# Three scheduling constants of an attention and mixture-of-experts kernel

### What is the reference?

```python
x = x + layernorm(attention(layernorm(x)))      # x: 4 x 1024 x 128, 16 heads of 8, relative position bias
x = x + layernorm(experts(layernorm(x)))        # 64 experts, 8 per token, capacity 128 rows, F = 64

def attention(x):
    q, k, v = split(layer_norm_affine(x) @ w_qkv + b_qkv)
    attn = softmax(q @ k.T * scale + bias, axis=-1)     # the row maximum is subtracted inside
    return (attn @ v) @ w_out + b_out

def experts(x):
    topk_idx, topk_w = route(x)                         # best 4 of 8 groups, then best 8 experts
    xe = zeros.at[sorted_e, pos].set(x[order // K], mode='drop')     # table: one row per expert slot
    ye = (silu(xe @ w1.T) * (xe @ w3.T)) @ w2.T
    out = segment_sum(ye[sorted_e, pos] * w, flat_t)    # 8 results per token
    return out + silu(x @ shared_gate.T) * (x @ shared_up.T) @ shared_down.T
```

### What does the change do?

The row maxima run at most 24 slots ahead of the steps instead of 26. Of the 60 scatters left after the last step, 10 instead of 12 stand ahead of the first inverse of the last chunk; 4 stand between the two inverses as before, and the last part of the older chunk, now 14 instead of 12, behind the second. All 8 banks that `add_shared` fills ahead of the last pieces are filled before TensorE waits for the last result scatters, instead of 5 before and 3 after.

```diff
-LEAD, FIRST_LEAD = 26, 20
+LEAD, FIRST_LEAD = 24, 20
-SHARED_EARLY = 5
+SHARED_EARLY = 8
-LEFT_RUNS = (12, 4)
+LEFT_RUNS = (10, 4)
```

### What does the profiler show before the change?

One profiled execution on the slowest core, in us unless ns is written; L12 is line 12 of the kernel. 1 busy time (PEld: TensorE's weight loads), 2 busy tenths in 40 slices (PEclk: granted clock), 3 DMA queues, 4 the chain that ended last, 5 costly groups with the idle time before them and its releaser, 6 DMA issues. The chain is left out here.

```text
span 1065.0 us, 16492 instructions
## 1 busy us (share of the span) xinstructions
PE 879.2 (83%) x5088; PEld 277.3 (26%) x5158; DVE 811.9 (76%) x1366; ACT 686.8 (64%) x1384; POOL 560.0 (53%) x730
## 2 busy tenths in 40 slices
PE   6647999999999999999999999999998434566285
PEld 3311222222222222222222222222222222454132
DVE  5797889889998988999998898999871271332067
ACT  5724777787787778778778877977887221254013
POOL 6880120112454745655464565556558777277635
PEclk9866999999999999999999999999999776686588
DMA  4894323111323332123323112100024000530296
GB/s 131 265 267 88 86 63 110 27 42 39 74 75 124 117 100 43 43 51 92 115 86 96 41 41 52 41 7 7 16 84 164 15 2 3 161 101 23 89 392 250
DMA packets 113279, 96.37 MB, mean 90 GB/s; under 512 B 54046, under 2 KB 89152, under 8 KB 111782
## 3 DMA queue, kind: packets, MB, share of 16 engines
q1 hardware_dynamic: 95798, 88.11, 27.8%
q0 software_dynamic: 14336, 4.25, 1.9%
q10 hardware_dynamic: 3056, 2.94, 1.2%
HBM read 49.36 MB, written 65.24 MB: 108 GB/s over the span
## 5 line engine op out<-in xcount | busy, mean ns | idle before, releaser
L1552 ACT ACTIVATE probs<-st_bank 128x512 f32<-128x512 f32 x1024 | 540.2, 601 | 168.9 <-PE st_bank L1648 161.1
L318 DVE TENSOR_REDUCE half_max<-s_pair 128x2 f32<-128x1024 f32 x512 | 604.9, 1214 | 57.4 <-PE s_pair L307 54.4
L1422 POOL DMA_INDIRECT table<-rows,keys_i x256 | 257.3, 1005 | 128.2 <-issue 69.6
L1648 PE MATMUL st_bank<-q_stack,k_stacks 98*128 98x512 bf16 (+1 forms) x954 | 299.7, 387 | 18.1 <-ACT probs L1552 11.5
L1657 PE MATMUL pv_bank<-probs,values 128*9 128x512 f32 x2048 | 268.3, 596 | 0.1
L307 PE MATMUL s_pair<-k_stacks,q_stack 64*128 64x512 bf16 x1024 | 203.3, 396 | 25.9 <-DVE half_max L318 21.1
L307 PEld LDWEIGHTS s_pair<-k_stacks,q_stack 64*128 64x128 bf16 x1024 | 49.0, 93 | 343.6 <-DVE half_max L318 185.7
L1648 PEld LDWEIGHTS st_bank<-q_stack,k_stacks 98*128 98x128 bf16 (+1 forms) x1024 | 75.4, 97 | 161.5 <-issue 68.2
L1858 POOL DMA_INDIRECT results<-out,ids x64 | 62.3, 973 | 36.8 <-ACT out L1920 21.8
L1311 POOL CAST shift<-minus_max 128x16 bf16<-128x16 f32 x32 | 6.5, 205 | 102.7 <-DVE minus_max L324 102.6
L2107 ACT ACTIVATE const_xfT<-const_xfT,lessE,rstdE 128x128 f32<-128x128 f32 x32 | 13.4, 482 | 60.6 <-POOL lessE L2100 60.6
(11 more groups left out here) (268 smaller groups left out, 871.7 us busy)
## 6 DMA issues: line engine op xcount, KB each, us to landing
results<-zeros SPq DMA_DIRECT2D x8, 2048.0 KB, 7.5
table<-blank SPq DMA_DIRECT2D x8, 772.0 KB, 6.0
probs<-table SPq DMA_DIRECT2D x16, 386.0 KB, 3.3
q_stack<-q_image SPq DMA_DIRECT2D x96, 64.0 KB, 2.4
k_stacks<-k_image SPq DMA_DIRECT2D x96, 64.0 KB, 2.6
k_image<-k_piece SPq DMA_DIRECT2D x16, 256.0 KB, 3.2
table<-rows,keys_i POOLq DMA_INDIRECT x256
k_stacks<-results SPq DMA_DIRECT2D x2, 2048.0 KB, 16.6
```

What stands on the lines that cost most here:

```text
L318: nc.vector.tensor_reduce(halves[:, h:HG:SIDE_HEADS, tile, half], stacks.s_pair[slot % S_SLOTS][:].rearrange("p (s k) -> p s k", s=SIDES), ...
L1422: pool.indirect_dma_start(out=table, out_offset=bass.IndirectOffsetOnAxis(ap=keys_i[c % 2][:, pick:pick + 1], axis=0), in_=rows[c % 2][:, ...
L1552: A.activation(probs[:, s % P_SLOTS, :], st_bank[at % ST_BANKS][:], ACT.Exp).then_inc(bank_free, 1)
L1648: M(bank(at)[:], k_stack[g][own, tile // PER, h, tile % PER * P:(tile % PER + 1) * P], q_stack[g][own, half, h, :], start=True, stop=True) ...
```

### How fast was the old version?

| what | before |
|---|---|
| device time, median of 3 runs (range) | 1066.7 us (1063.98 to 1066.75) |
| profiled execution, its own time / span | 1066.76 us / 1065.0 us |
| busy share: PE, DVE, ACT, POOL | 83%, 76%, 64%, 53% |
| chain that ended last: DMA, DVE, PE | 2%, 1%, 1% of the span |

### Did it help?

The edit hardly moved the run time (+0.36%).

| what | before | after |
|---|---|---|
| device time, median of 20 runs each (range) | 1065.93 us (1062.36 to 1068.48) | 1069.14 us (1066.06 to 1074.46) |
| ratio after / before, 95% interval | | 1.0036 (1.0026 to 1.0046) |
| profiled execution, its own time / span | 1066.76 / 1065.0 us | 1070.0 / 1068.2 us |

What follows compares the result with a forecast made beforehand. Each of the three places was taken as bound by something else, the units by TensorE (90% busy or more in nearly every slice). 1066.7 - 0.4 - 0.7 = 1065.6 us, 8 times in 10 between 1062.4 and 1067.8.

Steps and rivals of the forecast that it cites:

- Two slots fewer bring every step forward; 0.4 us of it reaches the end.: In the units: two slots fewer, 0.40 us each, bring steps up to 0.8 us earlier; 0.4 us gained at their end.
- The scatters in another order: the first inverse of the last chunk comes 2.6 us sooner, but no gain.: Behind the units: two scatters fewer at 1.28 us bring the inverse forward, but GpSimd's queue holds the same work; gain none.
- With three shared results moved ahead of the last landing, the next block and its loads start some 3 us sooner.: At the end: 4.57 us of shared results move into a 19.41 us idle wait; queued loads leave 0.7 us gain.
- Without the three shared results just ahead of it TensorE starts the last block at half clock, and it ends 2 us later: Last block: first pieces start at half clock, VectorE ends some 2 us later, at 1068 us; any slower outcome given 0.08.

### Why the kernel became slower, and where the prediction went wrong

The forecast was 1065.6 us, a difference within 0.3% as the likeliest case; the kernel takes 1069.14 us against 1065.93, 0.36% slower by the ratio of the runs. The main cause is the lead of the row maxima, 24 slots instead of 26: alone it made the kernel 0.50% slower (1070.7 us against 1065.7, interval 0.33 to 0.67%), while the other two parts of the change alone left it at 1065.81 us. With the shorter lead VectorE stops ten times, 6.1 us in all, for results that GpSimd now finishes later.

- **"Two slots fewer bring every step forward; 0.4 us of it reaches the end."** This is the step that failed. It priced the moved work and did not ask who waits for its result. In each unit GpSimd stops at one place of its order until the unit's last maximum is there. With 24 slots that maximum comes four steps later, and GpSimd waits 147 us instead of 103 us over the kernel. Behind that place stand the residual addition and, one unit on, the biased scores, and VectorE reads them at step 18 of a unit's 32. Before, they were done by then, the residual with little to spare: in one unit it ended at 311.80 us and was read at 311.91. The biased scores had 1.4 us to spare, but there GpSimd's wait grew by 3 us. Now VectorE stops for 4.8 us over five residuals and 1.3 us over five tiles of biased scores, and TensorE, which has only two banks of maxima in hand, stops behind it (for 0.59 us in the unit looked at). With VectorE's two reads moved from step 18 to step 20, and GpSimd's wait left as long as it was (146 us), the time came back to 1064.87 us, against 1065.7 for the kernel before beside it. In the 20 units where the ten waits fall, 4.9 of the 6.0 us lost came back. That shows the cause: it is not the wait of GpSimd as such, but VectorE's running into it. The other 1.2 us stay open, and what the moved reads would do with 26 slots was not run.
- The saved slots themselves were worth more than forecast: where the lead used to grow from 24 to 26, one unit took 22.1 us instead of 23.8, which is 1.7 us for two slots, 0.85 us a slot and not 0.40. That lies between TensorE's 0.40 and the 1.21 us of VectorE's reduction, so VectorE's share, which the forecast did not put into this gain, may weigh there too; this is argued, not tested. Making the two slots up at the end of the units cost 0.2 us (39.2 against 39.0 over the last two). The ten waits ate the gain up: from the first unit's output to the last it takes 4.7 us more.
- **"The scatters in another order: the first inverse of the last chunk comes 2.6 us sooner, but no gain."** The inverse did come 2.6 us sooner (15.9 us behind the last unit's output instead of 18.4), but the gain was missed by 1.3 us. From that output's copy to the last table scatter it took 85.46 and 85.81 us in the two kernels with 12 scatters ahead of the first inverse, 84.19, 84.19 and 84.22 us in the three with 10. With 12, GpSimd stands still for 1.92 us behind the first scatter after that inverse; with 10 it doesn't (the second scatter then takes 1.24 us, and 0.47 us pass before the fourth). That scatters and inverses form one queue without waits for data was right; the pause in it depended on what stood where, and why is open. In the time of the kernel with the two other parts alone the 1.3 us can't be seen: its ratio to the kernel before is 0.9997, between 0.9981 and 1.0014.
- **"With three shared results moved ahead of the last landing, the next block and its loads start some 3 us sooner."** This step failed too: they don't start sooner at all. The first VectorE instruction of the last block (the final sums and layer norm) comes 5.82 us behind the last result's landing, whether the three shared results stand between the two or not. In both the engine that issues the loads waits 4.2 us for TensorE's instruction sequencer, so the three shared results had run inside a wait that is there anyway; what fills it no run shows. The 0.7 us that was carried from this to the end did not come.
- **"Without the three shared results just ahead of it TensorE starts the last block at half clock, and it ends 2 us later"**, the strongest way to a slower time that the forecast named, was right in the clock and too large in its cost. The last block starts at a granted clock of 0.50 instead of 1.00, and VectorE waits 2.71 us for TensorE's first sum instead of 0.92 us; but before, it had waited 2.20 us for TensorE later in the block, and that wait is gone. From the block's start to the end it is 45.4 us against 45.0, and in the two other kernels that start it at half clock 45.5 and 44.4.

Each engine has its own instruction stream, and the engines meet only at semaphores: so says the Trainium skill, "Trainium Architecture — The Big Picture", section "Inside one NeuronCore". By that, an engine that waits holds up all that stands behind the wait in its own order, also what doesn't need the thing waited for; the trace agrees, as the residual addition has no use for the maxima and still started only after GpSimd's 1.19 us wait for them.

### What carries over to other kernels?

When a producer is moved later in an in-order program, don't stop at its price: find the consumer's wait, list what stands behind that wait on the same engine, and compare the time at which each of those results is finished with the time at which the next engine reads it. A half-idle engine (GpSimd, 52% busy) can carry the loss if a full one reads its results soon after. And before work is taken out of a wait at a block's boundary, check which engine the wait ends on and whether that work had made it longer.

### What did the runs show of the hardware?

The change of block costs the same in every trace: from the landing that ends the expert rounds to VectorE's first instruction of the last block 5.82, 5.82, 5.82, 5.83 and 5.82 us, of which the DMA-issuing engine shows 4.2 us as a wait for TensorE's sequencer, with three shared results in that time (4.57 us of TensorE in the kernel before, 5.11 us with the shorter lead alone) or with none. The stage of the expert rounds, the same in all five kernels but for the place of these three results, took 104.2 to 106.5 us from the last table scatter to the last landing, so that the 1.29 us that the changed kernel gained there against the kernel before can't be put down to the change.
